# Spread constants and sign factors moved within the prologue, and batch 0's second attention placed one tile of the second layer later

## The chip, the cores and the metric

The kernel runs on one core of a Trainium2 chip. The metric is the device time of one execution in microseconds (us), lower is better. The engines are TensorE (PE, with its weight loads as PEld), VectorE (DVE), ScalarE (ACT), GpSimd (POOL) and SyncE (SP), which here only issues DMAs. Each engine works through its own list of instructions in order, and they meet at semaphores.

## The reference

Eight batches of 512 tokens with 256 columns go through one attention block and one feed-forward block, both with a layer norm ahead and a residual around them. The attention weights come from distances between three-dimensional positions, and are the same for all 16 heads:

```python
V = x @ wv.T + bv
pos = x @ w3d.T + b3d
dist = pairwise_l2(pos)
attn = softmax(where(causal, -inf, -dist * scale))
out = (attn @ V) @ wo.T + bo
# feed forward, with weights of +1 and -1 from boolean kernels
h = relu(s0 * conn_dense(k0, concat([x, -x]))) * 2
h = relu(s1 * conn_dense(k1, h)) * 2
h = s2 * conn_dense(k2, h)
```

## The kernel before

All matmuls of the large layers work on pairs of fp16 numbers, a high and a low part, so that each k step has two matmuls (three where both sides are split). The output projection is folded into the values: `wvo` is the product of `wv` and `wo`, made in the prologue (`wvo_part` on TensorE, `wvo_hi` on ScalarE, `wvo_lo` on VectorE). Tokens go in tiles of 128. Layer 0 has 8 tiles of 128 features, layer 1 has 8, layer 2 gives 256 columns.

From batch 1 on a loop interleaves the feed-forward layers of batch n with the attention of batch n+1 and the values of batch n+2. Batch 0 is handled in a prologue that is written out by hand, in two halves of two token tiles (`half` 0 and 1, tiles 0 and 1 against 2 and 3). Its course: layer norm (`first_ln1_*`, `rstd1_of_half` on GpSimd by a power, `normalize1_early` on VectorE for the first half, `normalize1_late` on GpSimd for the second), turning the normalised tiles (`first_turn_xn1`, `late_turn_xn1`, with `first_xn1_hi`/`lo` and `late_xn1_hi`/`lo`), positions (`sum_positions`, `first_pos_neg`), coordinates of all tokens spread over the partitions (`spread_coords`, three axes), squares of differences (`first_squares` on ScalarE), sums (`first_sum_zx`, `first_sum_zxy` on VectorE), square root, exponential, split into `probs_hi` (ScalarE) and `probs_lo` (VectorE, which counts `probs_done`). TensorE then attends (`first_attend`), VectorE adds the residual (`softmax_reciprocal`, `softmax_scale`, `residual` into `x1_new`) and the second layer norm follows (`ln2_stats`, `first_ln2_*`, `first_normalize2`, `first_turn_xn2`, `first_h_hi`/`lo`). `residual` needs `x_biased`, which GpSimd makes (`first_bias`), which in turn needs `v_bias` of VectorE.

The weights of the layers are made from bytes in the same prologue. `code_w0` on VectorE (one operation of 1024 columns with two SBUF inputs) prepares layer 0's, and `w0_tile` on ScalarE and GpSimd finish them. The eight tiles of `w1` are spread over ScalarE (1 and 3), VectorE (7) and GpSimd (2, 4, 5, 0, 6); they all count `w1_made`, and TensorE waits for eight ahead of layer 1. They need `w_factors`, which come from the signs of the scales `s0` and `s1`; these scales arrive as one row (`constant_row`), are spread over the partitions by a matmul of ones and copied by VectorE into `small_cols`.

TensorE's list runs, behind the first attention: the late positions, one spread axis, the late values, two spread axes, the turning, four `keep_warm` matmuls (they compute nothing that is used), layer 0 of half 0, layer 1 of half 0 up to tile 3, the turning of batch 1 (`second_turn_xn1`), the attention of tiles 2 and 3, the positions of batch 1, the rest of layer 1 with the values of batch 1 in it, the turning of half 1, layer 2 of half 0, then half 1.

In layer 1 a matmul for k waits for the relu of the layer before; in layer 2 too. That wait is on `bank_free`, which VectorE counts in `first_relu_lo`:

```python
def first_layer2(half, s):
    ...
    for k in range(NF):
        if s == 0:
            pe.wait_ge(bank_free, half * HALF_USES + PAIRS + k // 2 + 1 + FBANKS)
```

`first_relu_lo`(0, PAIRS + j) is the low part of tiles 2j and 2j + 1 of layer 1, so layer 2's k = 6 and 7 hang on PAIRS + 3. `normalize1`(2), the first layer norm of batch 2 on VectorE, waits for `rstd1_of`(2) on GpSimd, which waits for `ln1_var`(2).

## Time and profile before

| what | us |
| --- | --- |
| median of 3 executions (412.32 to 412.76) | 412.66 |
| profiled execution, its own time | 412.68 |
| its span, first to last instruction | 410.9 |
| TensorE matmul busy in the span | 403.5 (98%) |
| VectorE busy | 290.3 (71%) |
| ScalarE busy | 207.4 (50%) |
| GpSimd busy | 68.6 (17%) |

The times of starts are counted from the beginning of the span. A row of the timeline groups neighbouring instructions of one kind: start, length, engine, line, operation, tiles, shape and count, and in brackets the idle time of the engine ahead of it and what ended it. A matmul's recorded length includes its way through the array, so lengths of neighbours overlap; distances between starts give their pace. Each engine has a table of groups and of its waits, and the windows give the busy time of all engines in a stretch together with the clock that TensorE was granted (1.00 is the full 2.4 GHz).

### The profile page before, as it was taken

To read this page: it belongs to the slowest core of one execution; us is meant where nothing else is said; L and a number is where in the kernel's file an instruction comes from. 1 tells how busy PE (TensorE), PEld (TensorE's weight loads), DVE (VectorE), ACT (ScalarE), POOL (GpSimd) and SP (SyncE) were. 2 spreads that over 40 slices of the span, in tenths; PEclk is the share of its full clock that TensorE was granted. 3 is DMA by queue.
4 is the path that set the end of the run, shared out by engine and by line. 5 is a ranking of instruction groups with operands and counts; after the bars stand their busy time and mean duration, and the time that the engine had idled before them with its cause. 6 is when DMAs were issued, how large, how long until landed. Compare 5 with 4: busy or idle time off the path is not lost.

```text
span 410.9 us, 7201 instructions
## 1 busy us (share of the span) xinstructions
PE 403.5 (98%) x2537; PEld 245.7 (60%) x2539; DVE 290.3 (71%) x682; ACT 207.4 (50%) x340; POOL 68.6 (17%) x102
## 2 busy tenths in 40 slices
PE   8899999999999999999999999999999999999997
PEld 4668888844557445664458445574457544574446
DVE  6888996978874898568865888758985784644222
ACT  4898287368422791258713694237912585123110
POOL 2963411302030020300230020300202001000000
DMA  7602524040305504252034314054043230041001
GB/s 209 189 1 93 141 78 101 4 139 16 102 3 129 153 0 102 54 116 111 17 85 128 103 51 102 0 128 153 0 102 77 27 128 2 0 105 51 0 2 51
DMA packets 47019, 31.36 MB, mean 76 GB/s; under 512 B 30608, under 2 KB 45080, under 8 KB 47000
## 3 DMA queue, kind: packets, MB, share of 16 engines
q1 hardware_dynamic: 46976, 31.11, 27.4%
q8 instruction: 11, 0.18, 0.2%
q14 instruction: 8, 0.07, 0.0%
q10 hardware_dynamic: 24, 0.00, 0.0%
HBM read 16.39 MB, written 4.24 MB: 50 GB/s over the span
## 4 chain that ended last, share of the span: by engine, by line
PE 91%; DVE 4%; ACT 2%; issue 1%; POOL 0%; DVEq 0%; ACTq 0%; POOLq 0%
PE fbank L1706 59%; PE fbank L1730 12%; PE fbank L1638 6%; PE mbank L1678 6%; PE mbank L1572 4%; PE fbank L1661 2%; ACT square L622 1%; PE fbank L1745 1%; PE mbank L1606 1%; PE fbank L1572 1%; DVE r L1195 1%; DVE xn L928 1%; DVE probs_lo L1058 0%; ACT r L684 0%; DVE stats L894 0%
## 5 line engine op out<-in xcount | busy, mean ns | idle before, releaser
L1706 PE MATMUL fbank<-r,w 128*128 128x512 f16 x896 | 196.5, 379 | 0.0
L1706 PEld LDWEIGHTS fbank<-r,w 128*128 128x128 f16 x896 | 87.7, 98 | 103.2
L737 ACT ACTIVATE r<-fbank 128x512 f16<-128x512 f32 x112 | 66.4, 594 | 114.9 <-PE fbank L1706 114.9
L1214 DVE SCALAR_TENSOR_TENSOR r<-fbank,r 128x512 f16<-128x512 f32 x112 | 76.7, 689 | 52.7 <-ACT r L737 52.6
L1730 PE MATMUL fbank<-w,r 128*128 128x256 f16 x448 | 52.6, 273 | 0.1
L1706 PE MATMUL fbank<-h_t,w 128*128 128x512 f16 x224 | 49.5, 379 | 0.0
L1730 PEld LDWEIGHTS fbank<-w,r 128*128 128x128 f16 x448 | 43.3, 98 | 8.2 <-DVE r L1214 1.7
L501 POOL TENSOR_TENSOR dist<-dist,causal 128x128 f32<-128x128 f32 x28 | 11.9, 455 | 162.9 <-ACT dist L701 162.9
L695 ACT ACTIVATE square<-coords_wide,pos_neg 128x128 f32<-128x128 f32 (+3 forms) x56 | 36.5, 731 | 5.0 <-DMA coords_wide<-coords_dram 5.0
L1706 PEld LDWEIGHTS fbank<-h_t,w 128*128 128x128 f16 x224 | 21.8, 98 | 25.1 <-DVE h_t L1170 0.2
L1638 PE MATMUL fbank<-r,w 128*128 128x256 f16 x256 | 29.6, 273 | 0.1
L611 ACT ACTIVATE v<-mbank 128x256 f16<-128x256 f32 x26 | 9.9, 385 | 36.0 <-PE mbank L1572 35.9
L1638 PEld LDWEIGHTS fbank<-r,w 128*128 128x128 f16 x256 | 24.6, 98 | 4.0 <-DVE r L1195 0.9
L1678 PE MATMUL mbank<-v,probs_hi 128*128 128x257 f16 x140 | 24.0, 273 | 0.0
L454 POOL TENSOR_TENSOR norm<-ve,neg_half 128x4 f32<-128x4 f32 x7 | 7.1, 1013 | 94.3 <-DVE ve L882 82.5
L972 DVE SCALAR_TENSOR_TENSOR v<-mbank,v 128x256 f16<-128x256 f32 x26 | 10.8, 423 | 16.1 <-ACT v L611 14.8
L1226 DVE SCALAR_TENSOR_TENSOR y<-fbank,out_factor,x_cur 128x512 f32<-128x512 f32 x13 | 9.8, 750 | 15.3 <-PE fbank L1730 15.3
L509 POOL TENSOR_TENSOR x_biased<-x_keep,v_bias 128x256 f32<-128x256 f32 x28 | 20.0, 746 | 0.0
L1572 PE MATMUL mbank<-wvo,xn_t 128*128 128x259 f16 (+1 forms) x156 | 19.5, 274 | 0.2 <-DVE wvo L1282 0.2
L1678 PE MATMUL mbank<-v,probs_lo 128*128 128x257 f16 x70 | 19.1, 272 | 0.0
L1148 DVE TENSOR_SCALAR xn<-x_new,norm 128x256 f32<-128x256 f32 x32 | 17.1, 591 | 1.1 <-POOL norm L459 1.1
L1118 DVE SCALAR_TENSOR_TENSOR x_new<-mbank,rsum,x_biased 128x256 f32<-128x256 f32 x32 | 15.5, 484 | 2.4 <-DVE rsum L1109 0.5
(163 smaller groups left out, 429.2 us busy)
## 6 DMA issues: line engine op xcount, KB each, us to landing
coords_wide<-coords_dram SPq DMA_DIRECT2D x7, 768.0 KB, 5.0
x_keep<-L_attn_x_dram SPq DMA_DIRECT2D x8, 512.0 KB, 3.8
x_cur<-x_new SPq DMA_DIRECT2D x8, 512.0 KB, 2.9
out_dram<-y SPq DMA_DIRECT2D x15, 256.0 KB, 2.5
x_in<-L_attn_x_dram SPq DMA_DIRECT2D x7, 512.0 KB, 4.1
k_bits<-L_ffn_k_dram SPq DMA_DIRECT2D x3, 512.0 KB, 8.1
x_in<-L_attn_x_dram SPq DMA_DIRECT2D x2, 128.0 KB, 2.2
wo_rows<-L_attn_wo_dram SPq DMA_DIRECT2D x1, 256.0 KB, 2.9
```

The source lines that it names most:

```text
L501: nc.gpsimd.tensor_tensor(diagonal, diagonal, causal[:, :], ALU.add).then_inc(masked, 1)
L509: nc.gpsimd.tensor_tensor(x_biased[:, t, :], x_keep[:, t, :], v_bias[:, :], ALU.add)\
L695: nc.scalar.activation(square[:, c, ROW[kt]:ROW[kt] + n], coords_wide[:, kt * P:SEQ, c], ACT.Square, bias=pos_neg[:, kt, c:c + 1]).then_in ...
L737: nc.scalar.activation(r[:, 0, use % NF, :], fbank[use % FBANKS][:, :], ACT.Relu)\
L1118: nc.vector.scalar_tensor_tensor(out=x1_new[:, t, :], in0=mbank[t % 2][:, 0:D], scalar=rsum[:, 1, t:t + 1], in1=x_biased[:, t, :], op0=ALU ...
L1148: nc.vector.tensor_scalar(xn2[:, t, :], x1_new[:, t, :], norm2[:, t, 0:1], norm2[:, t, 1:2], ALU.subtract, ALU.mult).then_inc(xn2_done, 1)
L1214: nc.vector.scalar_tensor_tensor(out=r[:, 1, use % NF, :], in0=fbank[use % FBANKS][:, :], scalar=0.0, in1=r[:, 0, use % NF, :], op0=ALU.ma ...
L1572: last = nc.tensor.matmul(banks[t][:, 0:columns], xn1_t[:, a, t, c, :], wvo[:, b, c, 0:columns], start=(c == 0 and (a, b) == (0, 0)), stop ...
L1638: last = nc.tensor.matmul(bank[:, s * HS:(s + 1) * HS], weights[:, k, m * P:(m + 1) * P], moving, start=(k == 0 and part == 0), stop=(k == ...
L1678: last = nc.tensor.matmul(mbank[qt % 2][:, 0:D + 1], e[:, col:col + P], v[:, b, kt, :], start=(kt == 0 and (a, b) == (0, 0)), stop=(kt == ...
L1706: last = nc.tensor.matmul(fbank[use % FBANKS][:, :], weights[:, k, m * P:(m + 1) * P], moving, start=(k == 0 and part == 0), stop=(k == k_ ...
L1730: last = nc.tensor.matmul(target[:, s * D:(s + 1) * D], r1[:, part, k, t * P:(t + 1) * P], w2[:, k, :], start=(k == 0 and part == 0), stop ...
```

## The change

1. `constant_row` is spread by TensorE behind the first spread axis, into `fbank[1]`, instead of behind `wvo_part`. VectorE copies it behind `largest_product`. `wvo_part` waits for that copy.
2. The two sign operations and four factor operations move from VectorE to GpSimd, between `rstd1_of_half`(1) and `normalize1_late`. On VectorE `bound_of`(0), `power_down`, `power_up` and `power_scales` go ahead of `first_sum_zx`.
3. GpSimd's list is rearranged: a `w1` tile directly behind the late normalisation, a wait for `probs_done` ahead of `first_bias`(0), and `first_bias`(1) ahead of `first_mask`(1). The `w1` tiles are now 0, 1, 4, 5, 6, 7 on GpSimd, 2 on ScalarE, 3 on VectorE, with one semaphore for each engine, and TensorE waits for each tile at its k step of layer 1.
4. On TensorE the late turn goes ahead of `keep_warm`, which has two matmuls instead of four; `first_attend` waits for `v_done` tile by tile; the third spread axis goes behind the turning, where four `keep_warm` matmuls are removed.
5. On TensorE layer 1's tile 4 and batch 1's positions go ahead of the attention of tiles 2 and 3. VectorE's list follows: `first_relu_lo`(0, PAIRS + 1) and the positions ahead of both residuals.
6. On VectorE `normalize1`(2) and `first_relu_lo`(0, PAIRS + 3) go ahead of `z_differences`(1). ScalarE's second group of squares is split in two around `first_h_hi`.

```diff
@@ GpSimd
             def w1_tile(c):
                 pool.wait_ge(k1_loaded[2 * c // NF], 16)
+                pool.wait_ge(factors_made, 4)
...
             rstd1_of_half(1)
+            pool.wait_ge(small_made, 2)
+            nc.gpsimd.tensor_scalar(signs[:, :], scales[:, 0:2], 0.0, 2.0, ALU.is_ge, ALU.mult).then_inc(signs_made, 1)
+            pool.wait_ge(signs_made, 1)
+            nc.gpsimd.tensor_scalar(signs[:, :], signs[:, :], -1.0, None, ALU.add).then_inc(signs_made, 1)
+            pool.wait_ge(signs_made, 2)
+            nc.gpsimd.tensor_scalar(w_factors[:, 0:1], signs[:, 0:1], 2.0 * W0_SCALE, None, ALU.mult)\
+                .then_inc(factors_made, 1)
...
             normalize1_late()
+            w1_tile(0)
             pool.wait_ge(keep_loaded, 16)
             pool.wait_ge(v_bias_made, 1)
+            pool.wait_ge(probs_done, 1)
             first_bias(0)
             w0_tile(1)
-            w1_tile(2)
-            w1_tile(4)
+            w1_tile(1)
             rstd2_of_half(0)
             pool.wait_ge(xn2_done, HT)
+            w1_tile(4)
             w1_tile(5)
-            w1_tile(0)
             w1_tile(6)
+            w1_tile(7)
+            first_bias(1)
             first_mask(1)
             rstd1_of(1)
-            first_bias(1)
@@ ScalarE
             w0_tile(0)
-            w1_tile(1)
+            w1_tile(2)
             first_squares(1, 0)
             v_hi(0, 2, late_v_banks)
             v_hi(0, 3, late_v_banks)
-            w1_tile(3)
+            first_squares(1, 1, slice(0, HT))
             first_h_hi(0)
-            first_squares(1, 1)
+            first_squares(1, 1, slice(HT, NT))
@@ VectorE
                 .then_inc(largest_found, 1)
+            dve.wait_ge(small_turned, 2)
+            nc.vector.tensor_copy(small_cols[:, SMALL:], fbank[1][:, 0:COORDS + 3]).then_inc(small_made, 1)
...
-            first_sum_zx()
             bound_of(0)
             power_down(0)
             power_up(0)
             power_scales(0)
+            first_sum_zx()
             first_sum_zxy()
...
             first_normalize2(0)
-            w1_tile(7)
+            w1_tile(3)
...
             second_xn1_lo()
-            softmax_factor(0, HT)
-            residual(0, HT)
-            ln2_stats(0, HT)
+            first_relu_lo(0, PAIRS + 1)
             positions_of_second()
             negate_pos(1)
-            for t in range(HT + 1, NT):
+            for t in range(HT, NT):
...
             first_ln2_var(1)
-            first_relu_lo(0, PAIRS + 1)
...
             v_lo(1, 3)
+            normalize1(2)
+            first_relu_lo(0, PAIRS + 3)
             z_differences(1)
-            first_relu_lo(0, PAIRS + 3)
-            normalize1(2)
             first_h_lo(1)
@@ TensorE
-            spread_coords(0, AXES)
+            spread_coords(0, AXES[:1])
+            pe.wait_ge(rows_loaded, 4 * 16)
+            nc.tensor.matmul(fbank[1][:, 0:COORDS + 3], ones[0:1, :], constant_row[:, :], start=True, stop=True)\
+                .then_inc(small_turned, 1)
+            spread_coords(0, AXES[1:])
...
             sum_bounds(mbank[0], largest_product[:, :], P)
+            pe.wait_ge(small_made, 2)
...
-            pe.wait_ge(small_made, 2)
             values(0, 1, D)
-            keep_warm(coord_bank[0], 4)
             pe.wait_ge(xn1_late_done, HT)
             pe.wait_ge(squares_done, NS_OPS // 2)
             late_turn_xn1()
+            keep_warm(coord_bank[0], 2)
             pe.wait_ge(probs_done, 1)
-            pe.wait_ge(v_done, HT)
             for qt in range(HT):
+                pe.wait_ge(v_done, qt + 1)
                 first_attend(qt)
...
-            spread_coords(1, LATE_AXES[1:])
+            spread_coords(1, LATE_AXES[1:2])
...
             first_turn_xn2(0)
-            keep_warm(fbank[0], 4)
+            spread_coords(1, LATE_AXES[2:])
...
-            pe.wait_ge(w1_made, NF)
...
             second_turn_xn1()
+            first_layer1(0, 4)
+            pe.wait_ge(xn1_t_done, ND + 1 + ND)
+            sum_positions(fbank[3], range(NT))
             pe.wait_ge(probs_done, 2)
             pe.wait_ge(h_done, ND)
             for qt in range(HT, NT):
                 first_attend(qt)
-            pe.wait_ge(xn1_t_done, ND + 1 + ND)
-            sum_positions(fbank[3], range(NT))
-            first_layer1(0, 4)
             first_layer1(0, 5)
             pe.wait_ge(pos_done, NT)
+            pe.wait_ge(x1_done, HT + 1)
             values(1, 0, D)
```

## Rows read from the trace of the kernel before

**Rows 1.** Windows: stretch, busy us of each engine (instructions), granted clock, DMA share, GB/s.

```profile
15.00:20.00 5.00, 3.51 (x38) 2.70 (x38) 4.34 (x9) 4.58 (x8) 4.80 (x5) 1.00 0.62 161
...
100.00:200.00 100.00, 99.97 (x579) 56.31 (x578) 75.47 (x178) 53.63 (x86) 15.80 (x25) 1.00 0.30 79
```

**Rows 2.** Timeline of TensorE, 15 to 55 us: start, length, instruction, idle before.

```profile
18.25 0.38 PE L1606 MATMUL mbank<-v,probs_hi 128*128 128x257 f16 x2 [1.44 <-DVE v L972]
...
23.68 0.78 PE L1617 MATMUL mbank<-ident,xn 128*128 128x128 f32 x4 [0.69 <-DVE xn L1148]
...
25.34 3.70 PE L1638 MATMUL fbank<-h_t,w 128*128 128x256 f16 x32
29.00 7.44 PE L1638 MATMUL fbank<-r,w 128*128 128x256 f16 x64
36.28 1.59 PE L1537 MATMUL fbank<-ident,xn 128*128 128x128 f32 x8
38.11 0.39 PE L1606 MATMUL mbank<-v,probs_hi 128*128 128x257 f16 x2 [0.24 <-DVE probs_lo L1058]
...
50.66 0.60 PE L1617 MATMUL mbank<-ident,xn 128*128 128x128 f32 x4
51.10 3.66 PE L1661 MATMUL fbank<-w,r 128*128 128x256 f16 x32
```

**Rows 3.** Timeline of VectorE, 15 to 38 us.

```profile
15.22 1.22 DVE L1242 SCALAR_TENSOR_TENSOR w_code<-k_bits 128x1024 uint16<-128x1024 uint16 x1
16.35 1.08 DVE L1058 SCALAR_TENSOR_TENSOR probs_lo<-probs,probs_hi 128x384 f16<-128x384 f32 x1
...
18.02 0.68 DVE L953 TENSOR_TENSOR xn_t<-fbank,xn_t 128x512 f16<-128x512 f32 x1
...
19.74 0.48 DVE L1118 SCALAR_TENSOR_TENSOR x_new<-mbank,rsum,x_biased 128x256 f32<-128x256 f32 x1 [0.55 <-DVE rsum L1109]
...
34.92 2.13 DVE L928 TENSOR_SCALAR xn<-x_in,norm 128x256 f32<-128x256 f32 x4 [0.92 <-POOL norm L445]
36.98 1.08 DVE L1058 SCALAR_TENSOR_TENSOR probs_lo<-probs,probs_hi 128x896 f16<-128x896 f32 x1
```

**Rows 4.** GpSimd: two timeline rows, then groups by line (ns min/median/max, first and last start).

```profile
0.87 0.10 POOL L528 MEMSET neg_half<- 128x4 f32 x1
...
12.46 2.79 POOL L465 TENSOR_SCALAR xn<-x_in,norm 128x256 f32<-128x256 f32 x2
...
L450 POOL TENSOR_TENSOR norm<-ve,neg_half x2: 715/888/1060, 4.3 to 11.3; 128x2 f32<-128x2 f32 x2
...
L488 POOL TENSOR_TENSOR x_biased<-x_keep,v_bias x4: 728/906/1565, 15.5 to 35.5; 128x256 f32<-128x256 f32 x4
...
L493 POOL TENSOR_SCALAR w<-k_bits,w_factors x5: 1195/1196/2133, 19.2 to 26.8; 128x1024 f16<-128x1024 uint8 x5
```

**Rows 5.** Timeline of ScalarE, 15 to 25 us.

```profile
15.69 0.52 ACT L642 ACTIVATE probs_hi<-probs 128x384 f16<-128x384 f32 x1
...
23.20 1.27 ACT L667 ACTIVATE w<-k_bits,w_factors 128x1024 f16<-128x1024 uint8 x1
```

**Rows 6.** Timeline of VectorE, 41 to 54 us.

```profile
41.64 0.16 DVE L1104 RECIPROCAL rsum<-mbank 128x1 f32<-128x1 f32 x1
...
44.34 1.55 DVE L1148 TENSOR_SCALAR xn<-x_new,norm 128x256 f32<-128x256 f32 x2 [0.23 <-POOL norm L459]
...
48.90 0.17 DVE L887 TENSOR_SCALAR ve<-norm 128x4 f32<-128x4 f32 x1
48.98 0.98 DVE L972 SCALAR_TENSOR_TENSOR v<-mbank,v 128x256 f16<-128x256 f32 x2
...
51.49 0.69 DVE L1195 SCALAR_TENSOR_TENSOR r<-fbank,r 128x512 f16<-128x512 f32 x1
52.10 1.37 DVE L940 TENSOR_SCALAR xn<-x_in,norm 128x256 f32<-128x256 f32 x4
```

**Rows 7.** Timeline of GpSimd, 45 to 51 us.

```profile
49.15 1.06 POOL L445 TENSOR_TENSOR norm<-ve,neg_half 128x4 f32<-128x4 f32 x1 [2.00 <-DVE ve L887]
```

More of the change, by code:

```diff
@@ L224, in block_kernel @@
         w0_made = sem("w0_made")
-        w1_made = sem("w1_made")
+        w1_by_pool = sem("w1_by_pool")
+        w1_by_scalar = sem("w1_by_scalar")
+        w1_by_vector = sem("w1_by_vector")
         w2_made = sem("w2_made")
@@ L492, in w1_tile @@
                 pool.wait_ge(k1_loaded[2 * c // NF], 16)
+                pool.wait_ge(factors_made, 4)
                 nc.gpsimd.tensor_scalar(w1[:, c, :], k1_bits[:, c, :], w_factors[:, 1:2], w_factors[:, 2:3],
-                                        ALU.mult, ALU.add).then_inc(w1_made, 1)
+                                        ALU.mult, ALU.add).then_inc(w1_by_pool, 1)
             def mask(i):
@@ L542, in _ @@
             rstd1_of_half(1)
+            pool.wait_ge(small_made, 2)
[5 more added lines that the diff above has]
+                .then_inc(factors_made, 1)
+            nc.gpsimd.tensor_scalar(w_factors[:, 1:2], signs[:, 1:2], 2.0 * W1_SCALE, None, ALU.mult)\
+                .then_inc(factors_made, 1)
+            nc.gpsimd.tensor_scalar(w_factors[:, 2:3], signs[:, 1:2], -W1_SCALE, None, ALU.mult)\
+                .then_inc(factors_made, 1)
+            nc.gpsimd.tensor_scalar(w_factors[:, 3:4], signs[:, 0:1], -2.0 * W0_SCALE, None, ALU.mult)\
+                .then_inc(factors_made, 1)
             normalize1_late()
+            w1_tile(0)
             pool.wait_ge(keep_loaded, 16)
             pool.wait_ge(v_bias_made, 1)
+            pool.wait_ge(probs_done, 1)
             first_bias(0)
             w0_tile(1)
-            w1_tile(2)
-            w1_tile(4)
+            w1_tile(1)
             rstd2_of_half(0)
             pool.wait_ge(xn2_done, HT)
+            w1_tile(4)
             w1_tile(5)
-            w1_tile(0)
             w1_tile(6)
+            w1_tile(7)
+            first_bias(1)
             first_mask(1)
             rstd1_of(1)
-            first_bias(1)
             rstd2_of_half(1)
@@ L667, in w1_tile @@
                 nc.scalar.activation(w1[:, c, :], k1_bits[:, c, :], ACT.Identity, bias=w_factors[:, 2:3],
-                                     scale=w_factors[:, 1:2]).then_inc(w1_made, 1)
+                                     scale=w_factors[:, 1:2]).then_inc(w1_by_scalar, 1)
             def first_h_hi(half):
@@ L1249, in w1_tile @@
                 nc.vector.tensor_scalar(w1[:, c, :], k1_bits[:, c, :], w_factors[:, 1:2], w_factors[:, 2:3],
-                                        ALU.mult, ALU.add).then_inc(w1_made, 1)
+                                        ALU.mult, ALU.add).then_inc(w1_by_vector, 1)
             def bound_of(j):
@@ L1345, in _ @@
             wvo_lo(1)
-            dve.wait_ge(small_turned, 2)
-            nc.vector.tensor_copy(small_cols[:, SMALL:], mbank[1][:, 0:COORDS + 3]).then_inc(small_made, 1)
-            dve.wait_ge(small_made, 2)
-            nc.vector.tensor_scalar(signs[:, :], scales[:, 0:2], 0.0, 2.0, ALU.is_ge, ALU.mult).then_inc(signs_made, 1)
-            dve.wait_ge(signs_made, 1)
-            nc.vector.tensor_scalar(signs[:, :], signs[:, :], -1.0, None, ALU.add).then_inc(signs_made, 1)
-            dve.wait_ge(signs_made, 2)
-            nc.vector.tensor_scalar(w_factors[:, 0:1], signs[:, 0:1], 2.0 * W0_SCALE, None, ALU.mult)\
-                .then_inc(factors_made, 1)
-            nc.vector.tensor_scalar(w_factors[:, 1:2], signs[:, 1:2], 2.0 * W1_SCALE, None, ALU.mult)\
-                .then_inc(factors_made, 1)
-            nc.vector.tensor_scalar(w_factors[:, 2:3], signs[:, 1:2], -W1_SCALE, None, ALU.mult)\
-                .then_inc(factors_made, 1)
-            nc.vector.tensor_scalar(w_factors[:, 3:4], signs[:, 0:1], -2.0 * W0_SCALE, None, ALU.mult)\
-                .then_inc(factors_made, 1)
             dve.wait_ge(wvo_summed, ND + 1)
@@ L1619, in first_turn_xn2, with wait_for_w1 @@
                     last.then_inc(xn2_turned, 1)
+            def wait_for_w1(c):
+                if c == 2:
+                    pe.wait_ge(w1_by_scalar, 1)
+                elif c == 3:
+                    pe.wait_ge(w1_by_vector, 1)
+                else:
+                    pe.wait_ge(w1_by_pool, c + 1 if c < 2 else c - 1)
             def first_hidden(half, use, weights, source, k_tiles, tiles=(0, 1)):
@@ L1633, in first_hidden @@
                         if weights is w1 and m == 0:
+                            if half == 0:
+                                wait_for_w1(k)
                             pe.wait_ge(bank_free, half * HALF_USES + k // 2 + 1 + FBANKS)
@@ L1788, in _ @@
             wvo_part(1, 1)
-            pe.wait_ge(rows_loaded, 4 * 16)
-            nc.tensor.matmul(mbank[1][:, 0:COORDS + 3], ones[0:1, :], constant_row[:, :], start=True, stop=True)\
-                .then_inc(small_turned, 1)
             pe.wait_ge(bv_spread, ND)
```

## The prediction

> **What bounds the kernel now.** I read the windows first. From 70 us on TensorE has no gap: in the stretch from 100 to 200 us it is busy 99.97 of 100 us while VectorE stands at 75.5 [rows 1]. So from there on the kernel takes as long as its matmuls do, and a change of the prologue is worth just the time by which TensorE's stream arrives there earlier. I then followed TensorE in order of time. Its idle places up to 60 us are few: 1.44 us ahead of the first attention at 18.25, released by VectorE's `v_lo`, and 0.69 us ahead of the turning of batch 0's first half at 23.68, released by VectorE's normalisation; besides, four `keep_warm` matmuls lie between that turning and the first layer's start at 25.34 [rows 2]. One more place is hidden in a busy row. The turning of batch 1 at 36.28 has eight transposes, and the next work starts at 38.11. Four transposes later on go in 0.44 us (50.66 to 51.10), so 0.11 us each and 0.88 for eight: of the 1.83 us up to 38.11, 0.95 are waiting, first for the normalisation of batch 1, which VectorE ends at 37.05, and then for `probs_lo`, which it ends at 38.06 [rows 2, 3].
>
> **VectorE from 13 to 19 us** carries the first wait: behind the sign factors and `v_bias` come `code_w0` from 15.22 to 16.44, `probs_lo` to 17.43, two `v_lo`, and `late_xn1_lo` to 18.70 [rows 3]. I call the end of `late_xn1_lo` E: the positions of the late half, and after them everything up to the first layer, hang on it (4.98 us from E to the turning at 23.68, 10.3 us from E to the second layer at 29.00 [rows 2, 3]).
>
> **Part 1, the small constants.** VectorE loses six sign and factor operations with two waits between `wvo_lo` and `v_bias`, some 1.0 us by the 0.16 of another one-column operation [rows 6], so `code_w0` can go at about 14.3; the copy of the spread constants, as small, moves forward behind the work on the largest values. But ScalarE delivers `probs_hi` at 16.21 [rows 5], so `probs_lo`, which began at 16.35, can't begin before about 16.1: `power_scales` ahead of `first_sum_zx` helps `wvo_hi`(0), but `wvo_hi`(1) waits for TensorE's sums, and these slip by the constants' two matmuls that are put ahead of them. I leave 0.1 us there.
>
> **The same work on GpSimd** now stands between its `rstd1` and the late normalisation. No row shows a tiny GpSimd `tensor_scalar`; the nearest below is a memset at 0.10 us, the nearest above the power of two columns at 0.71 [rows 4]. I take 0.1 to 0.2 us each, since the power pays for its function, and half a microsecond of taking turns with VectorE's two sums: done about 13.4 to 13.8, where the normalisation began at 12.46. Then comes a conflict that decides this part. The rows show the two engines taking turns: one `x_biased` took 1.56 us beside `code_w0` against 0.73 alone, a `w1` tile 2.13 against 1.20, the power 1.06 against 0.71 [rows 4], and on the other side `probs_lo` of 384 columns took 1.08 us, the same as that of 896 columns later [rows 3]. The Trainium skill, page "SBUF — State Buffer", section "Who interferes with whom", says that a VectorE instruction with two SBUF inputs and a GpSimd instruction that reads SBUF exclude each other for the whole instruction; by that rule the new order makes the collision worse, and these rows agree with it. By turns, then: normalisation of tile 2 to 14.5 to 14.9, `code_w0` (wanted at 14.3) behind it for 1.1 us, tile 3 to 16.7 to 17.05, `probs_lo` (wanted at 16.1) behind that, at 17.1 to 17.5. The late turn on TensorE ends at 17.3 to 17.6, ScalarE's part takes 0.6 (a little over `probs_hi`'s 0.52 for fewer columns [rows 5]), VectorE's 0.68: E = 18.65 to 19.05, where it was 18.70. I take 18.8, **0.1 us later**. The wait of GpSimd for `probs_done` ahead of `first_bias` protects `probs_lo` from the bias alone; behind it are queued `w0_tile`(1), `w1_tile`(1) and `rstd2`, none of which is wanted before 22 us. The bounds: without any collision `probs_lo` goes at 16.1 to 16.7, the late normalisation ends at 15.9, E = 18.05. If the small operations cost 0.3 us each or more, `code_w0` gets its turn ahead of both tiles, `probs_lo` ahead of tile 3, and E = 20.0.
>
> **Part 2, the filling matmuls.** Two of the four behind `values` go, and the others move behind the late turn: both places lie in the wait up to 18.25, worth nothing. `first_attend`(0) may start one `v_lo` earlier, but the positions behind it wait for E: nothing either. The four ahead of the first layer go, and one spread (six matmuls, 0.66 us) comes in their place, taken out of the stretch in which TensorE then waits for the normalisation. What is late next is `h_lo`: ScalarE no longer has `w1_tile`(3) ahead of `h_hi` (1.27 us from 23.20 to 24.46 [rows 5]), but VectorE has a tile of its own ahead of `h_lo` as before. I get 0.24 us there. The last GpSimd tile of `w1`, on which the second layer's start waited, is now wanted only by the eighth k step, 1.5 us later; GpSimd has four tiles in place of three behind the normalisation, so that fits with little to spare. The first layer then takes 32 x 0.11 = 3.5 us in place of 3.66 [rows 2]: 0.16 us. If the four tiles are all delayed by the taking of turns, up to 0.3 us of this is lost.
>
> The gap of 0.55 us ahead of the first `x_new` at 19.74 [rows 3] has no releaser that I can name (its `rsum` was ready 0.55 us before). It may stay or go; ScalarE's squares would then hold `h_hi` back, so I count 0.1 us.
>
> **Part 3, the second attention one tile later.** The 0.95 us of waiting around the turning of batch 1 goes: normalisation no longer has `first_bias`(1) beside it, and `probs_lo` gets some 2 us more (16 matmuls of the second layer, 1.76, and 24 narrow ones of the positions). The positions now want `second_xn1_lo` right behind that tile: 0.1 us of a new wait.
>
> What it costs comes ten microseconds later. I count from A, the end of attention tile 3. VectorE went from the last reciprocal at 41.64 to the start of `xn2` at 44.34, 2.70 us [rows 6]: `xn2` at A + 2.8. From `xn2` to the end of `ln1_var`(2) it was 4.7 us and to the last `v_lo`(1,3) 5.4 us without its small waits [rows 6]: A + 7.5 and A + 8.2. GpSimd's `rstd1`(2) takes 1.06 [rows 7]: A + 8.65. The change puts `normalize1`(2) there, 1.37 us, ahead of `first_relu_lo`(0, PAIRS + 3), 0.69 us [rows 6], which is done at A + 10.65. TensorE needs it for k = 6 of the third layer. It has 48 matmuls of tiles 5 to 7, 24 of `values`, 4 transposes and 12 of the third layer up to there: 88 x 0.11 = 9.7, less a little for the overlap, A + 9.6. So **a wait of 1.05 us is new**. In the trace of before the relu was done at 52.18 and wanted at about 52.4. The bounds are 0.6 us (if the bias beside `xn2` slows it less: 1.55 us for two tiles [rows 6]) and 1.3. Nothing behind pays it back, since the whole chain of batch 1's attention hangs on TensorE's relus.
>
> **Sum** against the profiled execution, 412.68 us (span 410.9, the rest lies around it; the median is 412.66): E +0.1, first layer's start -0.24, its length -0.16, unknown gap -0.1, batch 1's turning -0.95, new small wait +0.1, new wait in the third layer +1.05. Together -0.2: **412.5 us**. A measurement of this kernel can tell about 0.2% (0.83 us) from no change, and the forecast lies within it.
>
> **Rivals.**
> A, the pieces pass one another without collision: E = 18.05 instead of 18.8, -0.75 us, 411.7; for it speaks that `v_bias`, `v_lo` and `late_xn1_lo`, which take one input from PSUM, show no such lengths, so the order can come out kinder than I have it; against it stand the four long rows above. Chance 0.2.
> B, the third layer doesn't wait, because VectorE catches up between 44 and 50 us: -1.05, so 411.4, with A together 410.7. For it: VectorE has 24 us idle in the hundred from 100 us on, so its work here may be less dense than I add it up; against it: the normalisation ahead of the relu has to wait for GpSimd's power, whatever VectorE does. Chance 0.2.
> C, slower: the small operations make GpSimd late, from the point where they end behind 14.3, when `code_w0` takes the turn ahead of the first tile. Then E = 20.0, +1.2, 413.7; `first_attend` is behind the late turn on TensorE's list and starts at 18.7. Chance 0.17.
> D, the clock: TensorE was granted 1.00 in every stretch, also in that with 1.44 us idle (15 to 20 us [rows 1]). With six filling matmuls fewer it will stand still for about 1.5 us twice. Should the grant fall to the lower level of 1.2 GHz for the first layer, its 3.5 us double: +3.5, 416. Chance 0.02.
> The forecast itself: 0.41.
>
> **The numbers.** 410.9 to 413.8 takes in A, B, and C, without their sums' far ends. Faster by over 0.2% come B, most of A with the gap at 19.24 gone, and a small part of the forecast: 0.36. Slower: C, D and the upper edge: 0.18. Within: 0.46.
>
> **What would show it.** In the profile after: GpSimd's two late normalisations with `code_w0` between them, ending near 17 (forecast) or 16 (A); TensorE's positions at about 18.9; first layer near 25.2; the attention of tiles 2 and 3 without a wait ahead; `first_relu_lo`(0, PAIRS + 3) behind `normalize1`(2), and a wait of TensorE on VectorE's `r` of about 1 us in the third layer's first tile, near 52. If that wait isn't there, the part on the third layer is wrong and the kernel is faster; if the late normalisation ends behind 17.5, C holds.

## The result and the profile after

The changed kernel takes 414.44 us, the median of 8 runs (413.89 to 415.81), beside 412.90 us for the kernel before on the same chip (8 runs, 412.32 to 414.15): a ratio of 1.004, 95% interval 1.0024 to 1.0057. It is slower by 1.5 us. The forecast was 412.5 and the range ended at 413.8. The profiled execution took 415.74 us, span 413.9, so it is one of the slower of the eight.

Windows of the changed kernel, with the columns of [rows 1]:

```profile
15.00:20.00 5.00, 2.51 (x13) 1.48 (x12) 2.07 (x5) 2.80 (x7) 5.00 (x5) 0.82 0.15 43
...
100.00:200.00 100.00, 99.97 (x579) 56.14 (x578) 76.29 (x178) 53.32 (x84) 14.34 (x24) 1.00 0.29 79
```

From 100 to 200 us TensorE is as full as in [rows 1]; the loss lies in the prologue. From 15 to 20 us TensorE works 2.51 us where it worked 3.51, and its granted clock is 0.82 where it was 1.00. Timeline of TensorE, against [rows 2]:

```profile
17.89 0.91 PE L1556 MATMUL fbank<-ident,xn 128*128 128x128 f32 x4 [2.49 <-POOL xn L467]
...
25.55 0.78 PE L1619 MATMUL mbank<-ident,xn 128*128 128x128 f32 x4 [1.02 <-DVE xn L1166]
...
30.67 7.50 PE L1651 MATMUL fbank<-r,w 128*128 128x256 f16 x64
38.01 1.46 PE L1539 MATMUL fbank<-ident,xn 128*128 128x128 f32 x8
39.30 1.91 PE L1651 MATMUL fbank<-r,w 128*128 128x256 f16 x16
41.50 0.75 PE L1584 MATMUL fbank<-wvo,xn_t 128*128 128x3 f16 x24 [0.29 <-DVE xn_t L978]
...
47.49 1.91 PE L1651 MATMUL fbank<-r,w 128*128 128x256 f16 x16
49.91 1.49 PE L1574 MATMUL mbank<-wvo,xn_t 128*128 128x256 f16 x12 [0.50 <-DVE v L990]
...
53.41 1.47 PE L1674 MATMUL fbank<-w,r 128*128 128x256 f16 x12
55.35 2.36 PE L1674 MATMUL fbank<-w,r 128*128 128x256 f16 x20 [0.47 <-DVE r L1213]
57.55 3.66 PE L1651 MATMUL fbank<-h_t,w 128*128 128x256 f16 x32
```

Two marks divide the loss. The second layer of half 0 starts at 30.67 where it started at 29.00: 1.67 us. From there to the first layer of half 1, at 57.55, it takes 26.88 us; before, that layer began at 54.59 (3.49 behind the third layer's 51.10 [rows 2]), after 25.59 us. That is 1.29 more, 2.96 in all, and the span is 3.0 longer. I call this stretch the section. The median has lost 1.5 us, the profiled execution 3.0; 0.8 us of the difference is a lower clock of TensorE, worked out further down.

GpSimd of the changed kernel holds the reason for the first part:

```profile
11.34 0.71 POOL L452 TENSOR_TENSOR norm<-ve,neg_half 128x2 f32<-128x2 f32 x1
12.04 0.47 POOL L547 TENSOR_SCALAR signs<-small_cols 128x2 f32<-128x2 f32 x1
12.60 0.57 POOL L549 TENSOR_SCALAR signs<-signs 128x2 f32<-128x2 f32 x1
13.25 0.24 POOL L551 TENSOR_SCALAR w_factors<-signs 128x1 f32<-128x1 f32 x1
...
13.79 0.21 POOL L557 TENSOR_SCALAR w_factors<-signs 128x1 f32<-128x1 f32 x1
13.97 3.86 POOL L467 TENSOR_SCALAR xn<-x_in,norm 128x256 f32<-128x256 f32 x2
```

The six small operations hold it for 1.93 us (12.04 to 13.97), and the two tiles behind them take 3.86 instead of 2.79 [rows 4], ending at 17.83. (Tile by tile it is 2.31 and 1.57 us, where one took 1.24 with `code_w0` out of the way. The first, beside `code_w0`, lost 1.07 us; the second, beside `probs_lo`, 0.33.) VectorE of the changed kernel, against [rows 3, 6]:

```profile
14.11 1.21 DVE L1260 SCALAR_TENSOR_TENSOR w_code<-k_bits 128x1024 uint16<-128x1024 uint16 x1
16.17 0.56 DVE L1076 SCALAR_TENSOR_TENSOR probs_lo<-probs,probs_hi 128x384 f16<-128x384 f32 x1 [0.85 <-ACT probs_hi L660]
...
19.47 0.69 DVE L971 TENSOR_TENSOR xn_t<-fbank,xn_t 128x512 f16<-128x512 f32 x1 [2.08 <-ACT xn_t L607]
...
47.38 1.54 DVE L1166 TENSOR_SCALAR xn<-x_new,norm 128x256 f32<-128x256 f32 x2 [0.81 <-POOL norm L461]
48.84 0.68 DVE L1213 SCALAR_TENSOR_TENSOR r<-fbank,r 128x512 f16<-128x512 f32 x1
49.44 0.74 DVE L990 SCALAR_TENSOR_TENSOR v<-mbank,v 128x256 f16<-128x256 f32 x2
...
53.31 1.38 DVE L958 TENSOR_SCALAR xn<-x_in,norm 128x256 f32<-128x256 f32 x4 [0.55 <-POOL norm L447]
54.61 0.68 DVE L1213 SCALAR_TENSOR_TENSOR r<-fbank,r 128x512 f16<-128x512 f32 x1
```

VectorE is relieved, as meant: `code_w0` at 14.11 instead of 15.22, `probs_lo` in 0.56 us instead of 1.08. Then it waits 2.08 us for the late tiles, and E is 20.16 instead of 18.70. The last five rows are the chain of the second attention: `v_lo`(1,0) stands behind `xn2` and a relu, and the relu at 54.61 behind the normalisation.

### The profile page after: what moved, and what is told of

It reads as the page before. It is cut to its first block, busy times and chain, and to the rows that moved or that the text cites. A ratio compares the mean times of both kernels' runs of the same rounds, so it can differ in the third digit from the quotient of the medians.

```text
span 413.9 us, 7204 instructions
## 1 busy us (share of the span) xinstructions
PE 404.3 (98%) x2533; PEld 245.6 (59%) x2533; DVE 289.4 (70%) x676; ACT 206.6 (50%) x339; POOL 71.6 (17%) x109
## 4 chain that ended last, share of the span: by engine, by line
PE 88%; issue 4%; DVE 4%; POOL 3%; ACT 1%; POOLq 0%; DVEq 0%
PE fbank L1719 58%; PE fbank L1743 12%; PE mbank L1691 6%; PE fbank L1651 5%; PE mbank L1574 3%; PE fbank L1674 1%; PE fbank L1758 1%; DVE stats L912 1%; PE fbank L1574 1%; POOL w L496 1%; POOL norm L447 0%; DVE r L1213 0%; DVE xn L1166 0%; POOL norm L461 0%; POOL x_biased L490 0%
## 5 line engine op out<-in xcount | busy, mean ns | idle before, releaser
L512 POOL TENSOR_TENSOR x_biased<-x_keep,v_bias 128x256 f32<-128x256 f32 x28 | 19.9, 741 | 0.0
```

Of the source, the lines that this page charges most:

```text
L512: nc.gpsimd.tensor_tensor(x_biased[:, t, :], x_keep[:, t, :], v_bias[:, :], ALU.add)\
```

## The experiments

The kernel before was run beside the others each time, on three chips: its median was 412.69 us beside the first four kernels (29 runs), 412.64 beside the next four (23 runs) and 412.77 beside the last four (30 runs). "Above before" means above the median of the same chip. I split the change into part 1 (the small operations on GpSimd), part 2 (the rest of the prologue: constants early, filling matmuls, tiles of `w1`) and part 3 (the attention one tile later).

### Part 1 taken back, part 3 kept

```diff
@@ GpSimd
-            pool.wait_ge(small_made, 2)
-            nc.gpsimd.tensor_scalar(signs[:, :], scales[:, 0:2], ...
...
@@ VectorE, behind wvo_lo(1)
+            dve.wait_ge(small_made, 2)
+            nc.vector.tensor_scalar(signs[:, :], scales[:, 0:2], ...
...
```

> The changed kernel, with the six sign and factor operations back on VectorE behind wvo_lo. Theory L (the constants on GpSimd make its late normalisation late, 17.83 against 15.25 us, and everything behind E, the end of late_xn1_lo, with it): the late normalisation ends at 15.0, E goes from 20.16 to about 18.3, TensorE's clock is never lowered, and the time comes to 412.4 to 412.8, 1.3 us below the changed kernel's undisturbed executions. Rival O (the order around the second attention alone made the kernel slower, and the prologue's shift is covered by later waits): no more than 0.3 us below the changed kernel.

Measured: 413.80 us (12 runs, 413.33 to 414.66), ratio 1.0023 (1.0013 to 1.0034), 1.1 above before. GpSimd, then TensorE:

```profile
12.11 2.56 POOL L467 TENSOR_SCALAR xn<-x_in,norm 128x256 f32<-128x256 f32 x2
```

```profile
28.68 7.50 PE L1651 MATMUL fbank<-r,w 128*128 128x256 f16 x64
...
47.90 1.49 PE L1574 MATMUL mbank<-wvo,xn_t 128*128 128x256 f16 x12 [0.50 <-DVE v L977]
...
53.35 2.36 PE L1674 MATMUL fbank<-w,r 128*128 128x256 f16 x20 [0.47 <-DVE r L1200]
55.54 3.66 PE L1651 MATMUL fbank<-h_t,w 128*128 128x256 f16 x32
```

E is 18.74 again and the second layer starts at 28.68, 0.32 earlier than before. The section takes 26.86, as in the kernel after, with the same three waits (the one ahead of the positions is again 0.29 us by the profile). So part 3 costs what it costs without part 1. The time missed the expectation of 412.4 to 412.8: this is 0.6 us below the changed kernel where theory L said 1.3, and rival O at most 0.3.

### Small operations on GpSimd, but behind the normalisation

```diff
+            normalize1_late()
             pool.wait_ge(small_made, 2)
             ...
-            normalize1_late()
```

> The changed kernel, with GpSimd's six small operations behind its late normalisation instead of ahead of it. Theory L: the normalisation begins at 12.1 and ends at about 14.7, code_w0 falls on its end or on the small operations only, E is 18.0 to 18.3, time 412.1 to 412.6. If not the place of the small operations but their mere presence on GpSimd costs (w1_tile and first_bias behind them late), the time stays above 413.3.

Measured: 414.53 us (12 runs, 413.49 to 414.80), ratio 1.0033 (1.0022 to 1.0044): no better than the change itself. The normalisation was free (13.05, 2.65 us), and yet the time stayed; the profile shows one thing that became late in its place, on VectorE:

```profile
20.15 0.48 DVE L1136 SCALAR_TENSOR_TENSOR x_new<-mbank,rsum,x_biased 128x256 f32<-128x256 f32 x1 [0.75 <-POOL x_biased L490]
```

The bias, behind the small operations and `w1_tile`(0), began at 19.39. From E to the second layer it takes 10.64 us here, against 9.93 to 9.95 in eight of the other profiles. The mean granted clock was 0.996 in 6 of the 12 runs, and these were 414.51 to 414.79 against 413.49 to 414.27 in five of the other six (the profiled one took 414.80). My expectation (412.1 to 412.6) missed; its alternative, above 413.3, holds: in this place too the 1.9 us on GpSimd make something late.

### Part 3 taken back, parts 1 and 2 kept

```diff
+            pe.wait_ge(probs_done, 2)
+            pe.wait_ge(h_done, ND)
+            for qt in range(HT, NT):
+                first_attend(qt)
+            pe.wait_ge(xn1_t_done, ND + 1 + ND)
+            sum_positions(fbank[3], range(NT))
             first_layer1(0, 4)
             ...
```

> The changed kernel, with the order of before around the second attention on TensorE (attention of tiles 2 and 3, positions, then tile 4 of layer 1) and VectorE's order of before there and around z_differences. Theory O: the waits of 0.67 us ahead of values(1, 2) and 0.63 us within layer 2 go, the wait around batch 1's turning comes back by 0.5 us: 0.7 to 1.0 us below the changed kernel, 413.0 to 413.3 in executions at full clock. Theory L alone: 0.3 us below at most.

Measured: 413.97 us (12 runs, 412.52 to 415.19), ratio 1.0024 (1.0009 to 1.0038). Parts 1 and 2 cost 1.3 us, not 0 or less. The time lies 0.5 us below the changed kernel, where 0.7 to 1.0 was expected, so this missed as well.

This kernel's one profile (413.96 us) does not show where part 1's share arises. The late tiles end at 17.53, but TensorE's values start only at 14.87, where they start at 14.12 in the kernel with part 1 taken back too. From there to the second layer both take as long: 14.67 and 14.63 us. So GpSimd's delay is hidden in this execution, behind a TensorE that is itself late (on this see the last section). The evidence for part 1 is the difference of the medians and, further down, the run with nine small operations.

### Eight more filling matmuls

```diff
             values(0, 1, D)
+            keep_warm(coord_bank[0], 8)
```

> The changed kernel, with eight more filling matmuls behind values(0, 1), 1.7 us of TensorE inside its idle 2.49 us ahead of the late turn. Theory D (the clock falls to the lower level behind that idle time in some executions, and the attention and the late turn run at half pace: two groups of executions, at 414.0 and 415.8): the granted clock stays at 1.00, all executions lie at 413.8 to 414.2. If the upper group has another cause, it stays.

Measured: 414.88 us (6 runs, 414.63 to 415.18), ratio 1.0045 (1.0027 to 1.0063); the granted clock was 1.00 in five of six and the time no lower, where 413.8 to 414.2 was expected. The fillers have a price of their own: the late turning starts at 17.65 though GpSimd's tiles end at 17.25. So this run alone doesn't decide the matter; with the next one it does: the low clock of the profiled execution isn't what makes the kernel slower in the median.

### The changed kernel again, and both parts taken back

> The changed kernel itself, beside the others on one chip. It should show the two groups again: executions with a mean granted clock of 0.999 or 1.000 at 413.9 to 414.3 us, and executions at 0.996 at 415.5 to 415.9.

Measured: 414.85 us (6 runs, 414.13 to 415.38), mean granted clock 1.00 in all. The two groups that I expected did not come: no run at 0.996, and two runs at 415.38. This confirms the loss without any fall of the clock: 2.2 us above before.

> The changed kernel with both suspects undone: the six sign and factor operations on VectorE, and the order of before around the second attention; what remains is the moved copy, the fewer filling matmuls and the new split of the w1 tiles. If the two parts are all of the loss and add up, layer 1 starts about 0.3 us earlier than before (28.7 against 29.0) and the waits behind it are those of before: 412.2 to 412.7. If something else in the change costs too, it stays above 413.

Measured: 412.64 us (12 runs, 412.19 to 413.77), ratio 1.0 (0.999 to 1.0009), as expected (412.2 to 412.7). Parts 1 and 3 are the whole loss; part 2 costs or brings less than the interval's 0.4 us.

### Part 3 alone, on the kernel before

```diff
             second_turn_xn1()
+            first_layer1(0, 4)
+            pe.wait_ge(xn1_t_done, ND + 1 + ND)
+            sum_positions(fbank[3], range(NT))
             pe.wait_ge(probs_done, 2)
             ...
```

> The kernel before with nothing but the new order around the second attention: tile 4 of layer 1 and batch 1's positions ahead of it on TensorE, and VectorE's list to match. Theory O (this order costs 1.2 us net: about 0.5 us of waiting around the turning goes, and 0.45 ahead of the positions, 0.66 ahead of values(1, 2) and 0.63 within layer 2 come): 413.6 to 414.0, with these three waits in the profile. Rival (these waits came from the prologue's different arrival, not from the order): 412.5 to 412.9. The forecast on record has this part at +0.2.

Measured: 414.41 us (6 runs, 413.96 to 415.37), ratio 1.0041 (1.0026 to 1.0057). That is above the expected 413.6 to 414.0, with the three expected waits. TensorE:

```profile
29.27 7.45 PE L1635 MATMUL fbank<-r,w 128*128 128x256 f16 x64
36.55 1.60 PE L1534 MATMUL fbank<-ident,xn 128*128 128x128 f32 x8
37.99 1.91 PE L1635 MATMUL fbank<-r,w 128*128 128x256 f16 x16
40.19 0.75 PE L1579 MATMUL fbank<-wvo,xn_t 128*128 128x3 f16 x24 [0.29 <-DVE xn_t L960]
...
46.19 1.91 PE L1635 MATMUL fbank<-r,w 128*128 128x256 f16 x16
48.61 1.49 PE L1569 MATMUL mbank<-wvo,xn_t 128*128 128x256 f16 x12 [0.52 <-DVE v L972]
...
52.12 1.47 PE L1658 MATMUL fbank<-w,r 128*128 128x256 f16 x12
54.06 2.36 PE L1658 MATMUL fbank<-w,r 128*128 128x256 f16 x20 [0.47 <-DVE r L1195]
56.25 3.66 PE L1635 MATMUL fbank<-h_t,w 128*128 128x256 f16 x32
```

Every wait can be had at 0.11 us a matmul. The turning starts at 36.55 and the next tile at 37.99: 1.44 for eight transposes of 0.88, so **0.56 us of waiting stays** and only 0.39 of the 0.95 goes. The positions are wanted at 37.99 + 1.76 = 39.75 and start at 40.19: 0.44. Batch 1's values are wanted at 47.95 and start at 48.61: 0.66. The third layer's k = 6 is wanted at 53.44 and starts at 54.06: 0.62. Together -0.39 + 0.44 + 0.66 + 0.62 = +1.33, and the section takes 26.98 - 25.59 = +1.39.

### The relu ahead of the normalisation

```diff
+            first_relu_lo(0, PAIRS + 3)
+            first_h_lo(1)
             z_differences(1)
             normalize1(2)
-            ...
```

> As the run with the signs on VectorE and the new attention order, but on VectorE first_relu_lo(0, PAIRS + 3) and first_h_lo(1) go ahead of z_differences(1) and normalize1(2). If the wait within layer 2 is the relu's place behind normalize1(2), as forecast, it goes and the time falls by 0.5 to 0.7 us to 413.1 to 413.3; the wait of 0.66 ahead of values(1, 2) stays. If VectorE is late altogether, the wait moves to layer 0 of the second half and nothing is gained.

Measured, on the kernel with part 1 taken back: 413.63 us (12 runs, 413.32 to 415.96), ratio 1.0025 (1.0012 to 1.0038), 1.0 above before where it is 1.1 without the edit: no gain that can be told from none. Expected were 413.1 to 413.3. The wait of 0.62 is gone, and the section is 26.25 long in place of 26.86; but the second layer of half 1 then waits, as TensorE shows:

```profile
54.81 3.66 PE L1651 MATMUL fbank<-h_t,w 128*128 128x256 f16 x32
58.62 7.55 PE L1651 MATMUL fbank<-r,w 128*128 128x256 f16 x64 [0.15 <-DVE r L1200]
```

It starts 3.81 us behind the first layer instead of 3.49, so 0.32 of the 0.61 is given back. The profiled executions differ by 0.3 us (413.63 and 413.32), the medians by 0.1.

> The kernel after with both parts that were found to cost taken back (the six sign and factor operations on VectorE, batch 0's second attention where it stood), and on VectorE the relu of pair PAIRS+3 and the residual of group 1 ahead of the differences for z and of the second half of batch 1's normalisation. In the kernel with both parts back TensorE waited 0.38 us for that relu within layer 2. Theory that this wait is on the path that sets the end: it goes, and half to all of it stays to the end, 412.2 to 412.5 us. Rival, that the operations now moved behind come late for the second layer of half 1 instead: the time stays at 412.6 or goes above it, and the trace has a new wait of 0.2 to 0.4 us behind the first layer of half 1.

(What this text calls the residual of group 1 is `first_h_lo`(1).) Measured, with part 3 taken back as well: 412.78 us (11 runs, 412.40 to 414.91), ratio 1.0003 (0.9989 to 1.0017). The rival holds: the wait within the third layer is gone and one of the same size stands ahead of the second layer (58.57, 3.82 behind 54.75). The two kernels of this edit differ only by part 3. Each against before on its own chip they lie 0.99 and 0.01 us above it: part 3 costs 1.0 us here.

### The tile of w1 behind batch 0's probabilities

```diff
-            w1_tile(0)
             ...
             first_bias(0)
+            w1_tile(0)
```

> The kernel before it in this job, and on GpSimd the tile of weights w1_tile(0) moved behind the wait for batch 0's probabilities. Theory that VectorE's first wait of the prologue is its 384 columns of probs_lo stretched beside GpSimd's weights (1.31 us in the kernel with the small operations on VectorE, 0.56 us where it ran alone in the kernel after): the stretch goes, the late tiles' xn is done 0.6 to 0.75 us earlier (18.0 to 18.2 instead of 18.74), the first layer starts some 0.5 us earlier and the time is 411.7 to 412.1 us. Rival, that the weights are now late: w1_tile(0) and first_bias(0) end 1.2 us later, attention waits for them as much as was won, and the time is 412.3 to 412.8 us.

This edit is made on the kernel just above (412.78 us). Measured: 413.19 us (11 runs, 412.63 to 413.53), ratio 1.0011 (1.0002 to 1.002); both priced outcomes (411.7 to 412.1, 412.3 to 412.8) missed. `probs_lo` took 0.56 us and E came 0.69 earlier, as expected (VectorE, this kernel):

```profile
16.80 0.56 DVE L1063 SCALAR_TENSOR_TENSOR probs_lo<-probs,probs_hi 128x384 f16<-128x384 f32 x1 [0.17 <-ACT probs_hi L647]
```

But TensorE's turning of batch 0 then waited 1.98 us where it had waited 1.51, so 0.22 was left at the second layer. The mean granted clock was 0.996 in 7 of the 11 runs, and these took 413.17 to 413.53 against 412.63 to 413.08 in the other four. The profiled execution is one of the four, so the trace doesn't show where the clock fell. An earlier E is not an earlier end.

### code_w0 behind the values

```diff
-            code_w0()
             ...
+            code_w0()
```

> The kernel after with batch 0's second attention back where it stood, and on VectorE the weights code_w0 moved from ahead of GpSimd's late normalisation to behind the values of group 1. Theory that what the six small operations cost on GpSimd is theirs plus a turn taken by code_w0 ahead of a tile of the late normalisation: the two tiles take 2.4 to 2.6 us together instead of 2.74 to 3.86, TensorE's late turning starts 0.5 to 1.2 us earlier than in the kernel after (at 16.7 to 17.3), and the time is 412.8 to 413.5 us against the 413.97 us of the kernel with only the attention put back. Rival, that the time of the small operations themselves decides (1.9 us of GpSimd ahead of the normalisation) and the turn is nothing: 413.8 to 414.1 us. Second rival, that ScalarE's weights, which read code_w0, are now late for the attention: 414.3 us or more, with a wait of TensorE for ScalarE from 19 us on.

Measured, on the kernel with part 3 taken back: 413.85 us (11 runs, 413.09 to 415.84), ratio 1.0024 (1.0011 to 1.0038). GpSimd, then VectorE:

```profile
14.60 2.48 POOL L467 TENSOR_SCALAR xn<-x_in,norm 128x256 f32<-128x256 f32 x2
```

```profile
18.06 1.55 DVE L1260 SCALAR_TENSOR_TENSOR w_code<-k_bits 128x1024 uint16<-128x1024 uint16 x1
19.54 0.68 DVE L971 TENSOR_TENSOR xn_t<-fbank,xn_t 128x512 f16<-128x512 f32 x1
```

The tiles were fast (1.24 us each, which is their length without `code_w0`), but `code_w0` now stood ahead of `late_xn1_lo`, which ScalarE's part (17.82 to 18.42) would have let go at 18.5: E = 20.22. The turn had only moved. The median lies in the first rival's range, but none of my three outcomes names what the trace shows, and the interval takes in more than one of them.

### Nine small operations on GpSimd, nothing else changed

```diff
+            for i in range(9):
+                nc.gpsimd.tensor_scalar(unused[:, i:i + 1], neg_half[:, 0:1], 2.0, None, ALU.mult)
             normalize1_late()
```

> The kernel before, unchanged but for nine small operations on GpSimd (one column each, into a tile that nothing reads) ahead of the late normalisation. At the 0.21 us that a factor took in the kernel after they hold GpSimd for 1.9 us, as long as the six operations that the change puts there. Theory that part 1 of the change costs through GpSimd's delay alone: the late normalisation starts at 14.0 to 14.6, the late turning is 0.6 to 1.2 us later and the time is 413.4 to 413.9 us, although VectorE has nothing taken from it. Rival, that GpSimd's delay is hidden and the loss is in what else changes with the move (spread constants that come late for attention): 412.5 to 412.8 us.

Measured: 413.97 us (8 runs, 413.45 to 414.31), ratio 1.0023 (1.0012 to 1.0033), 1.2 above before and just over the expected 413.4 to 413.9. GpSimd, VectorE and TensorE in turn:

```profile
12.61 1.85 POOL L545 TENSOR_SCALAR unused<-neg_half 128x1 f32<-128x1 f32 x9
14.43 3.90 POOL L466 TENSOR_SCALAR xn<-x_in,norm 128x256 f32<-128x256 f32 x2
```

```profile
15.62 1.22 DVE L1245 SCALAR_TENSOR_TENSOR w_code<-k_bits 128x1024 uint16<-128x1024 uint16 x1
...
19.71 0.69 DVE L956 TENSOR_TENSOR xn_t<-fbank,xn_t 128x512 f16<-128x512 f32 x1 [1.74 <-ACT xn_t L592]
```

```profile
18.39 0.66 PE L1557 MATMUL fbank<-ident,xn 128*128 128x128 f32 x4 [1.76 <-POOL xn L466]
```

VectorE has lost nothing and TensorE's list is the old one; 1.85 us of small operations alone give the long tiles (3.90), a late turn that starts 2.2 us later than before (18.39 against 16.21) and E = 20.40, which is 1.7 later. From the values to the second layer it takes 16.27 us, 1.3 more than before. So GpSimd's delay is enough to cost what part 1 costs.

## Why the prediction was wrong

**The frame held.** The stretch behind the prologue is unchanged, and the two marks account for 2.96 of the 3.0 us between the profiled executions. Of the 1.67 us at the first mark 0.83 is clock: from the end of the late tiles to the second layer the profiled execution takes 12.84 us, and the kernel after in its second profile and the one with part 3 taken back, both without a fall of the clock, take 12.01.

**Part 1, E at 18.8: the step that failed first** is GpSimd's sum. Two terms were too small. The small operations: the 0.1 to 0.2 us each, done by 13.8, were 0.21 to 0.57 each, done at 13.97, though they could begin at 12.04, 0.4 us earlier than the normalisation did in the unchanged order. A tile of the normalisation: I had put 1.1 us, while 2.79 for two was in [rows 4], and the kernel with `code_w0` later gives 1.24 for one alone. The turn of `code_w0` I had right, at 1.1 (1.07 measured). So 13.97 + 2 x 1.24 + 1.07 and another 0.33 beside `probs_lo` = 17.85, in the trace 17.83, against my 16.7 to 17.05. E followed 2.33 us behind it where I had allowed about 2.0; without a fall of the clock it is 2.07, so that term was right and E would have been 19.9. Rival C named this mechanism and its price (+1.2, E = 20.0), but put its point of decision at small operations that end behind 14.3. They ended at 13.97, the first tile started 0.14 us ahead of `code_w0`, and C held nevertheless. The nine operations put on alone cost C's 1.2 us in the median; that the number fits so well is in part luck, since their E is 1.7 later.

What is E limited by? By two chains. One is VectorE's list of `probs_lo`, two `v_lo` and `late_xn1_lo`, which follows TensorE's values: in six of the fourteen profiles `probs_lo` took 1.08 to 1.31 us beside GpSimd's work and E is 4.68 to 4.70 us behind the values' first matmul, and in two it took 0.56 and E is 4.03 to 4.04 behind. The other is GpSimd's late tiles: E is 2.07 behind their end in the kernel after without a fall of the clock (18.31), with the nine operations (18.33) and with part 3 taken back (17.53). In the kernel before the second chain would have given 15.25 + 2.07 = 17.3, so GpSimd had 1.4 us to spare; the change takes 1.9 and, with the turn, 1.1 more. The forecast followed that queue to a wrong end and did not work out this reserve. The reserve hangs on the first chain: the late tiles must end within 4.70 - 2.07 = 2.63 us of the values' first matmul. They end 3.91 behind it in the profiled execution and 4.06 with the nine operations, but 2.51 in the second profile of the kernel after and 2.66 with part 3 taken back, where TensorE's values were late themselves and the delay on GpSimd cost next to nothing.

**Part 2 was right** where it could be seen. From the values' first matmul to the second layer the kernel before needs 14.98 us; with part 2 alone it is 14.63, 0.35 less, where I had summed 0.4 and 0.1 for a gap. From E to the first layer it is 6.39 us in place of 6.64 (0.25, forecast 0.24), and that layer takes 3.54 in place of 3.66 (0.12, forecast 0.16); the gap of 0.55 us ahead of the first `x_new` stays. A wait of 0.53 us for the relu in the third layer (52.61 where 50.76 + 1.32 is due) takes it back, so that kernel stays at 412.64. In its trace VectorE's `z_differences`, ahead of that relu, waited 0.85 us for the DMA of `coords_wide` and began at 50.47, against 49.88 before. The forecast saw that the relu had only 0.2 us to spare there and didn't carry the earlier TensorE on to it.

**Part 3, -0.95 + 0.1 + 1.05 = +0.2: the step that failed is the first term**, then a missing one. The 0.95 is two waits. Only that for `probs_lo` (0.39) goes behind a tile of the second layer; the other 0.56 are the transposes' own, ahead of that tile, and they wait for the normalisation whatever follows (in the kernel after 0.41, since eight transposes take 1.29 there). Next, the positions wait 0.44 us, not 0.1: one tile (1.76 us) is too short for the chain of turn, ScalarE and `second_xn1_lo`. Then the third: I counted only the relu as late, but `values`(1,2) wants its bank from `v_lo`(1,0), which the move has put behind `xn2` and a relu (read from the releaser and the list; no run moved `v_lo` alone). With the relu itself the chain gives 0.66 + 0.62 = 1.28 us, near the 1.05 and just inside its bound of 1.3: the mechanism stood, at two places instead of one. Counted from the start of `xn2`, the relu is done 7.9 us later in the kernel after (47.38 to 55.29), as in the forecast (A + 2.8 to A + 10.65; one of its steps is 0.1 too high, since 7.5 and 1.06 make 8.56 and not 8.65). Sum +1.33 instead of +0.2; rival B, that the third layer doesn't wait, is out.

**Rival D** showed itself, at a chance of 0.02. In the profiled execution TensorE stood 2.49 us idle, and the windows behind that show its granted clock:

```profile
18.00:19.00 1.00, 1.00 (x5) 0.69 (x6) 0.00 (x0) 0.16 (x1) 1.00 (x2) 0.58 0.02 6
19.00:20.00 1.00, 1.00 (x5) 0.57 (x4) 0.53 (x1) 1.00 (x2) 1.00 (x3) 0.50 0.75 211
```

0.50 is the level of 1.2 GHz, granted to most of the turn and to the attention, not to the first layer as I had supposed, and it cost 0.83 us instead of 3.5. The runs with a mean of 0.996 took 415.74 and 415.81, the others 413.89 to 415.76. So it adds to the far end of the spread and doesn't make the median: the same kernel run again had no such run and 414.85 us.

**The sum by the runs.** Part 1 with part 2 costs 1.3 us, part 3 with part 2 1.1, part 3 alone 1.8, both together 1.5 and, the second time, 2.2. These don't simply add up. How far they cover each other stays open. That part 3 alone costs more in the median (1.8) than in its section (1.4) is seen in its profiled execution too: its values start at 14.28 instead of 14.02, and the second layer 0.27 us later. No kernel tried beats the one before: the two nearest, with both parts taken back, are at 412.64 and 412.78.

## What to carry to other kernels

Before work moves onto an engine that looks idle, follow the next thing that this engine delivers to the point where it is wanted: that reserve (here 1.4 us), less the work and less the turns that it meets there, is the price, not the engine's busy share. Such a reserve is a difference between two engines and moves with either: where TensorE itself was late, the same delay cost next to nothing. A wait in front of a place can be hidden by an insertion only if it lies behind the insertion; split a wait by its releasers first. And when a step moves behind another on one engine's list, go through every later item of that list for what it frees (a bank as well as a value).

## What was not expected of the hardware

- Tiny operations on GpSimd cost 0.20 to 0.24 us each even at one column, where VectorE's like start 0.07 apart, and 0.45 to 0.86 beside some of VectorE's work; six held the engine for 1.9 us, and for 2.1 in the second profile of the kernel after.
- Taking turns isn't symmetric. In the changed kernel the normalisation started 0.14 us ahead of `code_w0`, and its first tile took 1.07 us more than alone while `code_w0` kept its 1.21; with part 3 taken back it started 0.27 ahead, its first tile took its 1.25 as if alone, the second 1.50, and `code_w0` was lengthened to 1.36. With the eight more filling matmuls the lead was 0.27 again and all three lengths the same. That the lead decides was not tested. GpSimd and VectorE of the kernel with part 3 taken back:

```profile
14.79 2.74 POOL L467 TENSOR_SCALAR xn<-x_in,norm 128x256 f32<-128x256 f32 x2
```

```profile
15.06 1.36 DVE L1260 SCALAR_TENSOR_TENSOR w_code<-k_bits 128x1024 uint16<-128x1024 uint16 x1
```

  The two ran beside each other here for more than a microsecond at a joint loss of at most 0.4 us (0.26 of the second tile and 0.15 of `code_w0`). The Trainium skill, page "SBUF — State Buffer", section "Who interferes with whom", calls the contention for the ports that the two share an exclusive lock. Taken as one excluding the other for its whole instruction, it fits the first of these profiles and not the second.
- The values started between 13.92 and 15.80 us in the fourteen profiles, and this moves all that follows. The reason can be read from the pace of the first spread matmuls. TensorE in the kernel after, then in its second profile:

```profile
8.33 0.81 PE L1596 MATMUL fbank<-xn_t,wvo 128*128 128x256 f16 x6
...
9.39 1.48 PE L1596 MATMUL fbank<-xn_t,wvo 128*128 128x256 f16 x12
```

```profile
10.34 2.41 PE L1596 MATMUL fbank<-xn_t,wvo 128*128 128x256 f16 x12
```

  They start 0.11 us apart in the first and 0.21 apart in the second up to 12.3 us. 0.21 is also their pace in the attention at 19.45 of the changed kernel, where the granted clock was 0.50. So TensorE still ran at its lower level of 1.2 GHz there, with no wait on another engine. The windows print 1.00 for this stretch, because the trace's record of the clock has no entry there; its first entry is a rise to 1.00. That comes at 7.2 to 7.9 us where the values started at 13.92 to 14.12, at 9.6 to 10.0 where they started at 14.58 to 15.04, and at 12.3 in the second profile (15.80); three traces have no entry. For the same reason the mean granted clocks of this text don't contain this stretch. The forecast's "granted 1.00 in every stretch" holds only behind the first rise. What sets the moment of the rise was not tried.
